# A table of chunk classes decides from which group on token tiles are summed in an expert loop

### What is the reference?

```python
x = layernorm(x + attention(x))                  # 4 x 1024 tokens, 16 heads of 16
scores = sigmoid(tokens @ router.T)
topk_idx, topk_w = route(scores, bias)           # 4 of 32 experts, from 2 of 4 groups of experts
hidden = silu(tokens @ gate_w[e].T) * (tokens @ up_w[e].T)
mixed  = sum over the 4 picks of topk_w * (hidden @ down_w[e].T)
shared = (silu(tokens @ sg.T) * (tokens @ su.T)) @ sd.T
x = layernorm(x + mixed + shared)
```

### Which lines change?

The table has 8 classes, one for each chunk. From it the kernel works out `done[c]`, the number of groups after which all rows of chunks 0 to c are out, and `most`, the largest of `done[c] - 4c`. Group `most + 1` is the first that sums a token tile beside its work; from there on every group takes one, up to and with the last group (33), at least 19 in all. The token tiles of chunks 0 to 6 that are left (up to 28 in all) are loaded by SyncE once `done[6]` groups are scattered, and added by VectorE behind the loop in the same three steps, ahead of all statistics. Only chunk 7 is summed from its picks by TensorE; for chunks 5 and 6 TensorE adds the finished row in `sx` to the shared expert's result.

```diff
-            with dve.Fori(1, quads - SUM_START) as quad:
+            with dve.Fori(1, begin) as quad:
                 pairs(quad, 0, True, True)
                 pairs(quad, 1, True, True)
...
+            pairs(begin, 0, True, True)
+            pairs(begin, 1, True, True, beside=lambda: sum_loaded(0))
+            with dve.Fori(1, later) as tile:
+                quad = dve.snap(dve.to_reg(begin + tile))
                 pairs(quad, 0, True, True, beside=lambda: sum_row(tile - 1))
-                pairs(quad, 1, True, True, beside=lambda: sum_halves(tile))
-            pairs(quads - 1, 0, True, True, False, lambda: sum_row(SUM_GROUPS - 1))
+                pairs(quad, 1, True, True, beside=lambda: sum_loaded(tile))
+            pairs(quads - 1, 0, True, True, False, lambda: sum_row(later - 1))
             pairs(quads - 1, 1, True, False, False)
             label_rows(quads * 2 - 1, 1, None, True)
...
+            sum_loaded(later)
+            left = groups_left(dve)
+            dve.wait_ge(S["e_left"], left * 16)
+            sum_row(later)
+            with dve.Fori(later + 1, EARLY_TILES) as tile:
+                at_z = (tile - LEFT_FROM) * (TOPK * DM)
+                sum_halves(tile, wgu_sb[:, bass.ds(at_z, 2 * DM)], wgu_sb[:, bass.ds(at_z + 2 * DM, 2 * DM)])
+                sum_row(tile)
...
-            dve.wait_ge(S["e_sum"], FIRST_TILES)
+            dve.wait_ge(S["e_sum"], EARLY_TILES)
             moments(0, 0, TPC)
             moments(1, 0, TPC)
-            add_picks(4, range(TPC))
...
# SyncE, behind its loop
+            sp.wait_ge(S["ws_ready"], quads * 2)
             for par in range(2):
-                sp.wait_ge(y_scattered[par], quads * 32 - 32 * LATE_GROUPS)
-            load_picks(FIRST_CHUNKS)
+                sp.wait_ge(y_scattered[par], done_before_last * 32)
+            with sp.Fori(later + 1, EARLY_TILES) as tile:
+                sp.dma_start(wgu_sb[:, bass.ds((tile - LEFT_FROM) * (TOPK * DM), TOPK * DM)],
+                             z.rearrange("(n k) c -> n (k c)", k=TOPK)[bass.ds(tile * P, P), :])\
+                    .then_inc(S["e_left"], 16)
...
# ScalarE, the load beside a group
-                    act.wait_ge(y_scattered[i], quad * 32 - 32 * SUM_LAG)
+                    act.wait_ge(y_scattered[i], quad * 32 - 32)
...
# TensorE, behind its loop
-            sum_down(5)
-            pe.wait_ge(S["cy_copied"], quads * 2)
-            sum_rows(4)
-            sum_down(6)
-            sum_down(7)
-            sum_rows(5)
-            sum_rows(6)
-            sum_rows(7)
+            for g in range(ONLY_ROWS, CH):
+                sum_down(g)
+            pe.wait_ge(S["e_sum"], EARLY_TILES)
+            for g in range(ONLY_ROWS, CH):
+                sum_rows(g)
```

More of the change, by code:

```diff
@@ L34 @@
 SUP = GRP // 4 // HALF
[L35 to L38, removed]
+EARLY_CHUNKS = CH - 1
+EARLY_TILES = EARLY_CHUNKS * TPC
+ONLY_ROWS = 5
+VE = CH * NE
 GATE_BANKS = ((6, 7), (0, 1))
@@ L45 @@
 DOWN_AT_ONCE = 5
-SUM_BANKS = {4: 6, 5: 0, 6: 2, 7: 4}
+SUM_BANKS = {5: 0, 6: 2, 7: 4}
 ROW = DM + 8
@@ L68, in groups_behind @@
     return -(-(left - NE * (P - 1)) // P) // QUAD
[L71 to L78, removed]
+MIN_QUADS = NTOK * TOPK // P // QUAD
+MAX_QUADS = (MAXTILES + QUAD - 1) // QUAD
+MIN_LATER = min(groups_behind(c) + TPC * c if c < CH - 2 else TPC * c for c in range(CH - 1)) - 2
+MAX_LATER = EARLY_TILES - 2
+MIN_BEGIN = CT * TOPK // P // QUAD + 1
+MAX_BEGIN = MAX_QUADS - 1 - MIN_LATER
+LEFT_FROM = MIN_LATER + 1
+MIN_DONE = EARLY_CHUNKS * CT * TOPK // P // QUAD
+COUNTED_FROM = MIN_QUADS - 4
+assert MIN_LATER == 18 and MIN_BEGIN >= 3 and LEFT_FROM + 2 * QUAD < EARLY_TILES
 def chunk(n):
@@ L202, in build @@
         dnm = [over(late, 320 + g * TPC, TPC) for g in range(CH)]
-        cums = sb("cums", [P, CLASSES - 1, NE])
+        cums = sb("cums", [P, CH - 1, NE])
         region_e = sb("region_e", [P, NE])
@@ L214, in build @@
         pend = over(prod, 8 * VE + 3 * NE, 2, VE)
-        assert 10 * VE + 3 * NE <= 2048
+        done_u = over(prod, 10 * VE + 3 * NE, CH).bitcast(U32)
+        done_q = over(prod, 10 * VE + 3 * NE + CH, CH).bitcast(U32)
+        done = over(prod, 10 * VE + 3 * NE + 2 * CH, CH)
+        lead = over(prod, 10 * VE + 3 * NE + 3 * CH, CH)
+        most = over(prod, 10 * VE + 3 * NE + 4 * CH, 1)
+        ahead = over(prod, 10 * VE + 3 * NE + 4 * CH + 1, 1)
+        assert 10 * VE + 3 * NE + 4 * CH + 2 <= 3072 and 2 * VE <= KC * DM
         jump = over(wfc_sb.rearrange("p k c -> p (k c)"), 0, VE)
@@ L245, in build @@
         early_sum = wqkv_sb.rearrange("p k c -> p (k c)")[:, 2 * CT:2 * CT + 2 * DM]
[L246 to L249, removed]
+        zt = over(wgu_sb, 3 * TPC * TOPK * DM, TPC * TOPK, DM).rearrange("p (t k) c -> p t k c", k=TOPK)
+        assert (EARLY_TILES - LEFT_FROM) * TOPK * DM <= 3 * TPC * TOPK * DM
         banks = [bank(f"bank{i}") for i in range(8)]
@@ L262, in build @@
         yscat0 yscat1
-        e_free e_z e_half e_sum
-        d_a d_ps dst_ready dmv_ready dveps_ready drstd_ready dnm_ready o2_ready stored""".split()
+        e_free e_z e_half e_sum e_left
+        d_ps dst_ready dmv_ready dveps_ready drstd_ready dnm_ready o2_ready stored""".split()
         S = {name: sem(name) for name in SEMS}
@@ L270, in build @@
         y_scattered = [S["yscat0"], S["yscat1"]]
-        z_loaded = {g: [sem(f"z_loaded{g}_{t}") for t in range(TPC)] for g in range(FIRST_CHUNKS, CH)}
+        z_loaded = [sem(f"z_loaded{t}") for t in range(TPC)]
         NSMALL = 5 * 16
@@ L275, in build @@
         NBIG = 6
-        QUADS = PADS
+        QUADS, BEGIN, LATER, LEFT, DONE = (PADS + i for i in range(5))
         block = ctx.enter_context(nc.Block())
@@ L289, in n_quads, with first_group, later_groups, groups_left @@
             eng.wait_ge(S["tab_ready"], 1)
-            return eng.value_load(tab[0:1, QUADS:QUADS + 1], min_val=NTOK * TOPK // P // QUAD - COUNTED_FROM,
-                                  max_val=(MAXTILES + QUAD - 1) // QUAD - COUNTED_FROM) + COUNTED_FROM
+            return eng.value_load(tab[0:1, QUADS:QUADS + 1], min_val=MIN_QUADS - COUNTED_FROM,
+                                  max_val=MAX_QUADS - COUNTED_FROM) + COUNTED_FROM
+        def first_group(eng):
+            return eng.value_load(tab[0:1, BEGIN:BEGIN + 1], min_val=0, max_val=MAX_BEGIN - MIN_BEGIN) + MIN_BEGIN
+        def later_groups(eng):
+            return eng.value_load(tab[0:1, LATER:LATER + 1], min_val=0, max_val=MAX_LATER - MIN_LATER) + MIN_LATER
+        def groups_left(eng):
+            return eng.value_load(tab[0:1, LEFT:LEFT + 1], min_val=0, max_val=MAX_LATER - MIN_LATER) + 1
         def quad_experts(eng, quad):
@@ L518, in _ @@
                 load_rows(quad, 1, False)
[L521 to L525, removed]
-            for par in range(2):
-                sp.wait_ge(y_scattered[par], quads * 32 - 32 * LATE_GROUPS)
-            load_picks(FIRST_CHUNKS)
+            later = later_groups(sp)
+            done_before_last = sp.value_load(tab[0:1, DONE:DONE + 1], min_val=0,
+                                             max_val=MAX_QUADS - MIN_DONE) + MIN_DONE
+            sp.wait_ge(S["ws_ready"], quads * 2)
+            for par in range(2):
+                sp.wait_ge(y_scattered[par], done_before_last * 32)
[3 more added lines that the diff above has]
+                    .then_inc(S["e_left"], 16)
             for par in range(2):
                 sp.wait_ge(y_scattered[par], quads * 32)
-            for g in range(FIRST_CHUNKS + 1, CH):
-                load_picks(g)
+            for t in range(TPC):
+                at = (EARLY_TILES + t) * P
+                sp.dma_start(zt[:, t, :, :], z.rearrange("(n k) c -> n k c", k=TOPK)[at:at + P, :, :])\
+                    .then_inc(z_loaded[t], 16)
         @block.gpsimd
@@ L626, in _, with quads_with_ends @@
             invert_sums(CH - 1, CH, 2, TPC)
-        def quads_with_ends(eng, quads, body, beside=None):
+        def quads_with_ends(eng, quads, body):
             body(0, 0, False, True)
             body(0, 1, True, True)
-            with eng.Fori(1, quads - (SUM_START if beside else 1)) as quad:
+            with eng.Fori(1, quads - 1) as quad:
                 body(quad, 0, True, True)
                 body(quad, 1, True, True)
[L634 to L640, removed]
             body(quads - 1, 0, True, True)
@@ L952, in pairs, with load_early @@
                     copy_y(n - 1, 1 - par, None if first else (quad * 32 if par else quad * 32 - 32))
-            def load_early(quad, tile, par):
-                if par:
-                    return
+            def load_early(quad, tile):
                 act.wait_ge(S["e_free"], tile + 1)
                 for i in range(2):
-                    act.wait_ge(y_scattered[i], quad * 32 - 32 * SUM_LAG)
+                    act.wait_ge(y_scattered[i], quad * 32 - 32)
                 act.dma_start(early_z[:, :], z.rearrange("(n k) c -> n (k c)", k=TOPK)[bass.ds(tile * P, P), :])\
```

(99 more changed lines are left out.)

### Where does the old version spend its time?

The page is one execution under the profiler, slowest core; times in us unless marked ns, Lnnn a source line. Parts: engine busy times, 40 slices in busy tenths (PEclk is TensorE's granted clock), DMA queues, the critical chain, the costliest instruction groups (busy, mean ns, idle before and its releaser), DMA issues.

```text
span 598.8 us, 16290 instructions
## 1 busy us (share of the span) xinstructions
PE 544.4 (91%) x4820; PEld 423.4 (71%) x4821; DVE 342.3 (57%) x1158; ACT 299.0 (50%) x631; POOL 291.5 (49%) x302
## 2 busy tenths in 40 slices
PE   5979999999989899989888999999988888888895
PEld 2445568677665677766437999999977777777784
DVE  2032557697975698678934444444455545555764
ACT  1324463765847374442314666666654544554363
POOL 5000000564677567577750666666554545454722
PEclk9989999999999899999997999999998988999999
DMA  7898987897888789799623445555666656567498
GB/s 259 228 237 210 236 229 195 264 265 217 249 242 262 219 262 408 260 406 344 211 88 88 146 157 159 169 170 164 210 210 186 211 176 207 189 201 242 164 374 328
DMA packets 125821, 135.35 MB, mean 226 GB/s; under 512 B 76872, under 2 KB 107087, under 8 KB 125136
## 3 DMA queue, kind: packets, MB, share of 16 engines
q1 hardware_dynamic: 105984, 87.53, 50.2%
q0 software_dynamic: 12672, 34.10, 15.0%
q10 hardware_dynamic: 7120, 13.13, 7.1%
HBM read 74.79 MB, written 60.96 MB: 227 GB/s over the span
## 4 chain that ended last, share of the span: by engine, by line
PE 45%; DMA 23%; SPq 9%; issue 9%; POOL 5%; DVE 3%; ACT 2%; DVEq 1%; ACTq 1%; POOLq 0%
PE bank L993 40%; DMA pick_rows<-prod,ids 5%; PE bank L1352 4%; DMA prod<-expert_rows 3%; POOL expert_rows L573 3%; DMA wgu_sb<-pick_rows 3%; DMA o_slots<-wgu_sb 3%; DMA wd_sb<-o_slots 2%; SPq L354 2%; DMA wsgu_sb<-pick_rows 2%; DMA expert_rows<-stage,pos 2%; SPq L334 1%; DMA k_slots<-wd_sb 1%; SPq L363 1%; POOL pick_rows L607 1%
## 5 line engine op out<-in xcount | busy, mean ns | idle before, releaser
L607 POOL DMA_INDIRECT pick_rows<-prod,ids x134 | 134.1, 1001 | 119.3 <-ACT prod L930 77.4
L573 POOL DMA_INDIRECT expert_rows<-stage,pos x128 | 128.7, 1006 | 58.0 <-issue 35.4
L993 PE MATMUL bank<-prod 128*128 128x128 f32 x1088 | 138.6, 283 | 0.4 <-issue 0.3
L993 PEld LDWEIGHTS bank<-prod 128*128 128x128 f32 x1088 | 132.6, 199 | 1.0 <-ACT prod L921 0.7
L993 PE MATMUL bank<-wd_sb,wqkv_sb 128*128 128x512 f32 x192 | 91.6, 614 | 6.9 <-DMA wqkv_sb<-in_wqkv 6.1
L1831 DVE COPY prod<-wgu_sb 128x512 f32 x136 | 53.2, 433 | 62.1 <-issue 40.7
L930 ACT ACTIVATE prod<-bank,kept 128x256 f32<-128x256 f32 x136 | 57.1, 471 | 57.5 <-DMA pick_rows<-prod,ids 30.5
L993 PEld LDWEIGHTS bank<-wgu_sb 128*32 128x32 f32 x2048 | 58.7, 136 | 18.7 <-issue 15.5
L993 PE MATMUL bank<-wd_sb,prod 128*128 x272 | 70.8, 383 | 1.0 <-DVE prod L1848 1.0
L993 PE MATMUL bank<-wgu_sb 128*32 128x64 f32 x2048 | 65.8, 296 | 4.1 <-DMA wgu_sb<-k_slots 4.1
L993 PEld LDWEIGHTS bank<-wd_sb,wqkv_sb 128*128 128x128 f32 x192 | 35.1, 195 | 42.1 <-issue 36.1
(11 more groups left out here) (166 smaller groups left out, 692.1 us busy)
## 6 DMA issues: line engine op xcount, KB each, us to landing
prod<-expert_rows SPq DMA_DIRECT2D x136, 132.0 KB
wsgu_sb<-pick_rows ACTq DMA_DIRECT2D x16, 512.0 KB, 4.0
wgu_sb<-pick_rows SPq DMA_DIRECT2D x12, 512.0 KB, 9.9
wgu_sb<-in_wgu SPq DMA_DIRECT2D x2, 2560.0 KB, 13.1
expert_rows<-pad_rows SPq DMA_DIRECT2D x4, 1056.0 KB, 19.8
wd_sb<-in_xT SPq DMA_DIRECT2D x8, 512.0 KB, 5.3
q_slots<-wd_sb SPq DMA_DIRECT2D x16, 256.0 KB
k_slots<-wd_sb SPq DMA_DIRECT2D x16, 256.0 KB
```

Of the source, the lines that this page charges most:

```text
L573: pool.indirect_dma_start(xs, bass.IndirectOffsetOnAxis(ap=pos[e % 2][:, i, k:k + 1], axis=0), stage[:, i, k, :], None, bounds_check=XROWS ...
L607: pool.indirect_dma_start(z, bass.IndirectOffsetOnAxis(ap=index[:, j:j + 1], axis=0), rows[:, j, :], None, bounds_check=TOPK * NTOK - 1, o ...
L993: return pe.matmul(dst, lhsT, rhs, start=(k == 0), stop=(k == n - 1))
```

### How fast was the old version?

| what | before |
|---|---|
| timed executions | 591.46, 597.33, 597.53 us; median 597.33 |
| the profiled execution's own time | 600.71 us |
| its span in the trace | 598.8 us |
| TensorE matmul busy | 544.4 us (91%) |
| VectorE / ScalarE / GpSimd busy | 342.3 / 299.0 / 291.5 us |
| the chain that ended last, by engine | TensorE 45%, DMA 23%, SyncE's queue 9%, GpSimd 5%, VectorE 3% |
| granted TensorE clock, mean | 0.978 |

### What was predicted before the run?

It took row loads and scatters to bound the summing groups, and VectorE's adds, then ScalarE's scaling, the end. Loop +10 us and end +5 us sum to +15 us: 612 us predicted, range 600 to 624 us.

### Faster or slower?

Change in run time: +2.7%.

| | before | after |
|---|---|---|
| timed executions, median | 597.43 us (591.46 to 600.49, 10) | 613.36 us (608.36 to 620.24, 10) |
| ratio to before | 1 | 1.0267, 95% interval 1.0223 to 1.0310 |
| profiled execution: own time, span | 600.71, 598.8 us | 612.27, 610.5 us |
| last VectorE step of the expert loop ends at | 559.6 us | 570.6 us |
| from there to the end of the span | 39.2 us | 39.9 us |

What follows compares the result with a forecast made beforehand.

Steps and rivals of the forecast that it cites:

- A summed tile costs the loop 1.69 us: Expert loop: groups with a token-tile load follow each other at 7.87 us, against 6.18 us when TensorE bounds them.
- 22 tiles in the loop, 6 more than before: Expert loop: with `most` near 11, about 22 groups pay 1.69 us instead of 16, adding 10 us.
- Row loads and scatters end last then: Expert loop, from the first token-tile load on: these transfers, not TensorE, end last, costing 1.69 us per summed tile.
- The end grows by 5 us: Behind the loop: 44 us against 39.2; the 15.68 us load wait goes, VectorE's adds of about 6 left tiles replace it.
- The larger table has room: Before the expert loop: the longer table adds no time, since the loop's start waits for the row scatters.
- The strongest way to the other side: Loop and end: added groups are free, left tiles' loads are in at loop end, end shrinks 5 us; 592 us; faster: 0.12.

### Why was the prediction right in its total, and wrong in two of its terms?

The main cause of the measured 15.9 us is the loads that the change adds inside the expert loop: 8 loads of 512 KB (24 instead of 16). With the first 8 loads cut to 32 KB and everything else kept, the kernel took 599.1 us instead of 613.4; by the ratios to the kernel before (1.0048 and 1.0267) that is 13.1 us of the 15.9, by the medians 14.3.

- *A summed tile costs the loop 1.69 us (7.87 - 6.18).* The mechanism held. The size is near the top of what was seen: summing groups take 7.50 to 7.9 us over the traces, which is 1.3 to 1.7 us a tile. With small loads a summing group takes 6.33 to 6.43 us, so the adds themselves cost at most 0.25 us.
- *22 tiles in the loop, 6 more than before.* It is 24, 8 more, as the table gives `most` = 9 and not 11. The loop's term was +10 us and should have been 8 x 1.3 to 1.7, +11 to +14; the times speak for the upper end (13.1 us for the bytes, and 8 x 0.15 for the adds).
- *Row loads and scatters end last then.* Right: over the 24 summing groups TensorE waits 23.9 us for rows with full loads and 0.8 us with small ones. The prediction did not name VectorE, which waits, in order, for the load itself, ahead of the copy that releases the next row load. When the full bytes were moved into a dead tile with no such wait, the kernel took 1.0166 of the time before; with small loads alone it took 0.9752, and the changed kernel takes 1.0267. The bytes have by far the larger part; what is left for the wait is within the noise. Two halves of 256 KB instead of one load of 512 KB changed nothing (0.9994 of the time), so it is not one long burst.
- *The end grows by 5 us.* It grew by 0.7 us (39.9 against 39.2; over all traces, the kernel with the statistics put ahead left out, the end takes 39.0 to 40.0 us in the old form and 39.9 to 41.1 in the new). The loads came in 4.4 us after the loop, as forecast (4), a tile's add took 1.98 us (2), and ScalarE's eight chunks ran without a gap. The mis-sized part is the number of tiles left: 4 and not 6, so VectorE's adds ended 13.5 us after the loop and not 17.
- *The larger table has room.* It has: the old kernel with the 8-class table alone took 0.9991 of the time. What was overlooked are the two loop bounds that VectorE reads at the loop's entry, 1.24 us between two instructions that start together without them.
- *The strongest way to the other side, that the price belongs to the late groups and not to the loads,* fell: the eight groups 10 to 17 took 60.1 us with full loads and 50.6 us with small ones, and groups 10 to 16 took 6.18 us each in the kernel before with the 8-class table, which has no loads there.

That the sum of +15 us came so near the measured +15.9 is luck. One wrong guess, `most` near 11 where it is 9, made two errors of opposite sign: two tiles too few in the loop (2 x 1.69 = 3.4 us too little) and two too many behind it (about 4 us too much). Register reads (1.24), the 0.7 us of the end and what even small loads cost (8 x 0.15 us, 6.33 - 6.18) make 3.1 us, near the 2.9 us (0.48% of 597) that the kernel with 8 small loads lost against before.

Why nothing came back at the end: before, 12 tiles were loaded behind the last scatter and held the chain for 15.68 us, and ScalarE scaled the first five chunks meanwhile (567.85 to 580.0). Now 4 are, and they are off the chain, but all statistics wait for the left tiles of chunks 5 and 6, and behind them ScalarE's eight chunks, 20 us, run in a row. Putting four chunks' statistics ahead did not help (621.4 us). Their inverse waits on GpSimd until its scatters are done, VectorE waits for the inverse, and so the left tiles were all added only 22.9 us after the loop instead of 13.5. TensorE's sums of chunks 5 to 7, 14 us, start behind the last of these adds, and they then ended last.

### What carries over to other kernels?

A load put beside work costs nothing only while the loop has DMA time and in-order waits to spare. Take its price from a stretch that already carries such loads (here 1.3 to 1.7 us for 512 KB), multiply it by the loads to be added (count them from the inputs: here the count, not the price, was guessed wrong), and set it against what the end is bound by once they are gone: an end that then hangs on a serial chain on another engine gives nothing back. Before a step is moved forward on one engine, look at what its successor's engine has queued at that moment, and at what waits for the work that the step now stands ahead of.

### What was not expected of the hardware?

- Loads that raise the moved bytes from 173 to 215 GB/s, at a DMA share of 0.54 and 0.69, already make scatters and row loads of other queues land late; behind the loop the same engines moved 289 GB/s in the kernel before (559.6 to 598.8 us). A share far from 1 is no sign of room when each transfer's landing is waited for.
- The same code varies in that loop: its period with loads was 7.50 us in one trace and 7.89 in another of the same loop, while groups without loads take 6.18 us in each. Where the period with loads comes from to the tenth was not settled.
- Two reads of a loop bound from the table in SBUF into registers hold VectorE for 1.24 us, in each of the five traces that have them.
